# Turning attention probabilities on TensorE in two 64-row halves, with the value product placed in the same ring of banks

## The diff under test

Each turn of a block becomes two turns of half a block: rows 0 to 63 and rows 64 to 127 of the probabilities, each against a 64 x 64 identity, written to two different PSUM banks of 128 x 64 outputs. A step has four turns of eight blocks (16 half turns each) in place of eight turns of four. The banks now form two places of two banks, `(trA, trB)` and `(pv, trC)`; a turn takes one place, and the value product and the sum of parts take the place that is free at that time. Each copy out of PSUM still moves 128 x 512 elements, as eight pieces of 64 in place of four of 128; ScalarE still has five copies and VectorE three, in another order: ScalarE now does both exponentials and then all its copies. TensorE's order in a step becomes two scores, one turn, the value product, two scores, three turns.

```diff
-RING = 3
-VECTOR_FULLS = (0, 2, 4)
-SCALAR_FULLS = (1, 3, 5, 6, 7)
+HALF = P // 2
+TURNS = FULLS // 2
+TBLOCKS = NB * ROWS // TURNS
+VECTOR_FULLS = (2, 3, 5)
+SCALAR_FULLS = (0, 1, 4, 6, 7)
...
-        ring = (trA, trB, trC)
+        places = ((trA, trB), (pv, trC))
...
+        def turn_place(u, m):
+            return places[(u + (0, 1, 1, 0)[m]) % 2]
+
+        def product_place(u):
+            return places[(u + 1) % 2]
+
+        def turned_bank(u, j):
+            return turn_place(u, j // 2)[j % 2][:].rearrange("p (s t) -> p s t", t=HALF)
+
+        def half_of_turned(u, j):
+            c, m = divmod(j // 2, TURNS // ROWS)
+            at = c * P + j % 2 * HALF
+            return probT[:, u % 2, m * TBLOCKS:(m + 1) * TBLOCKS, at:at + HALF]
...
-                c, b = j // 4, j % 4 * 4
-                act.activation(
-                    probT[:, u % 2, b:b + 4, c * P:(c + 1) * P],
-                    ring[ring_index(u, j) % RING][:].rearrange("p (s t) -> p s t", t=P), ACT.Copy).then_inc(s_evA, 1)
+                act.activation(half_of_turned(u, j), turned_bank(u, j), ACT.Copy).then_inc(s_evA, 1)
...
                 if due(1):
                     exps(i, ROWS * (w - 1) + 1)
-                    copy_full(i, w - 1, 3)
                 if due(0):
                     exps(i, ROWS * w)
-                if due(1):
-                    copy_full(i, w - 1, 5)
-                    copy_full(i, w - 1, 6)
                 if due(PV_LAG):
                     copy_context(i, w - PV_LAG)
                 if due(1):
+                    copy_full(i, w - 1, 4)
+                    copy_full(i, w - 1, 6)
                     copy_full(i, w - 1, 7)
                 if due(0):
+                    copy_full(i, w, 0)
                     copy_full(i, w, 1)
...
                     copy_full(i, w - 1, 2)
+                    copy_full(i, w - 1, 3)
                 if due(SUM_LAG) and (w - SUM_LAG) % HG == 0:
                     copy_sum(i, (w - SUM_LAG) // HG)
-                if due(1):
-                    copy_full(i, w - 1, 4)
                 if due(0):
                     masked_min(i, UCH * w + 2)
+                if due(1):
+                    copy_full(i, w - 1, 5)
+                if due(0):
                     masked_min(i, UCH * w + 3)
-                    copy_full(i, w, 0)
...
-            def turn_probs(i, u, j):
...
-                for b in range(4):
-                    col = (j % 4 * 4 + b) * P
-                    mm = pe.transpose(dst[:, b * P:(b + 1) * P], prob[:, PLACE[t % PR], col:col + P], ident[:])
-                mm.then_inc(mine, 1)
+            def turn_probs(i, u, m):
...
+                place = turn_place(n, m)
+                for b in range(TBLOCKS):
+                    col = (at * TBLOCKS + b) * P
+                    for half in range(2):
+                        rows_of = slice(half * HALF, (half + 1) * HALF)
+                        mm = pe.transpose(place[half][:, b * HALF:(b + 1) * HALF],
+                                          prob[rows_of, PLACE[t % PR], col:col + P], ident[rows_of, rows_of])
+                        if b == TBLOCKS - 1:
+                            mm.then_inc(s_trD if 2 * m + half in VECTOR_FULLS else s_trA, 1)
...
                     scores(i, UCH * w)
+                    scores(i, UCH * w + 1)
                 if due(1):
                     turn_probs(i, w - 1, 1)
-                    turn_probs(i, w - 1, 2)
-                if due(0):
-                    scores(i, UCH * w + 1)
-                if due(1):
-                    turn_probs(i, w - 1, 3)
                 if due(PV_LAG):
                     context(i, w - PV_LAG)
                 if due(SUM_LAG) and (w - SUM_LAG) % HG == 0:
                     sum_parts(i, (w - SUM_LAG) // HG)
-                if due(1):
-                    turn_probs(i, w - 1, 4)
-                    turn_probs(i, w - 1, 5)
                 if due(0):
                     scores(i, UCH * w + 2)
-                if due(1):
-                    turn_probs(i, w - 1, 6)
-                if due(0):
                     scores(i, UCH * w + 3)
                 if due(1):
-                    turn_probs(i, w - 1, 7)
+                    turn_probs(i, w - 1, 2)
+                    turn_probs(i, w - 1, 3)
                 if due(0):
                     turn_probs(i, w, 0)
```

More of the change, by code:

```diff
@@ L310, in wait, with sum_at @@
             eng.wait_ge(s, value)
[L312 to L347, removed]
+        def turn_place(u, m):
[8 more added lines that the diff above has]
+            return probT[:, u % 2, m * TBLOCKS:(m + 1) * TBLOCKS, at:at + HALF]
+        def sum_at(v):
+            return min(HG * (v + 1), NPAIR * H - 1)
         block = ctx.enter_context(nc.Block())
@@ L906, in copy_context @@
                     wait(act, s_sum, i * (BU // HG) + u // HG)
-                act.activation(cpart[:, u % CR, :], pv[:, 0:PAIR], ACT.Copy).then_inc(s_ctx, 1)
+                act.activation(cpart[:, u % CR, :], product_place(u)[0][:, 0:PAIR], ACT.Copy).then_inc(s_ctx, 1)
             def step(i, w, first, over):
@@ L937, in _ @@
             high(7, 1)
+            copy_full(0, 0, 0)
             copy_full(0, 0, 1)
@@ L1109, in copy_full @@
                 wait(dve, s_trD, (i * BU + u) * len(VECTOR_FULLS) + at + 1)
[L1110 to L1113, removed]
+                dve.tensor_copy(half_of_turned(u, j), turned_bank(u, j)).then_inc(s_evD, 1)
             def masked_min(i, n):
@@ L1140, in copy_sum @@
                 wait(dve, s_cst[v % 2], 16 * (i * (BU // HG // 2) + v // 2))
-                dve.tensor_copy(csum[:, v % 2, :], ring[sum_index(v) % RING][:, 0:PAIR]).then_inc(s_sumc, 1)
+                at = sum_at(i * (BU // HG) + v)
+                dve.tensor_copy(csum[:, v % 2, :], product_place(at)[1][:, 0:PAIR]).then_inc(s_sumc, 1)
             def denominators(i, p):
@@ L1183, in _ @@
             low(7)
-            copy_full(0, 0, 0)
             for w in range(1, BU):
@@ L1221, in middle @@
                 if g == 0:
-                    copy_full(TRIPS, -1, 4)
+                    copy_full(TRIPS, -1, 5)
                     denominators(TRIPS, -1)
@@ L1271, in _ @@
             copy_full(TRIPS, -1, 2)
+            copy_full(TRIPS, -1, 3)
             middle(0)
@@ L1388, in scores @@
                 mm.then_inc(s_qk, 1)
-            def turn_probs(i, u, j):
[L1391 to L1403, removed]
-                for b in range(4):
-                    col = (j % 4 * 4 + b) * P
-                    mm = pe.transpose(dst[:, b * P:(b + 1) * P], prob[:, PLACE[t % PR], col:col + P], ident[:])
-                mm.then_inc(mine, 1)
+            def turn_probs(i, u, m):
+                n = i * BU + u
+                c, at = divmod(m, TURNS // ROWS)
+                t = ROWS * n + c
+                if n == 0 and m == 0:
+                    pe.wait_ge(s_tc, len(STEPS) * DC)
+                elif n == 0 and m == 1:
+                    pe.wait_ge(s_lo, len(STEPS) * DC)
+                elif m == 0:
+                    pe.wait_ge(s_evA, len(SCALAR_FULLS) * (n - 1) + 1 + SCALAR_FULLS.index(4))
+                    pe.wait_ge(s_evD, len(VECTOR_FULLS) * (n - 1) + 1 + VECTOR_FULLS.index(5))
+                elif m == 1:
+                    pe.wait_ge(s_evA, len(SCALAR_FULLS) * (n - 1) + 1 + SCALAR_FULLS.index(7))
+                elif m == 2:
+                    pe.wait_ge(s_evD, len(VECTOR_FULLS) * n + 1 + VECTOR_FULLS.index(3))
+                elif n >= 1:
+                    pe.wait_ge(s_ctx, n)
+                    wait(pe, s_sumc, (n - 1) // HG)
+                if m % (TURNS // ROWS) == 0:
+                    pe.wait_ge(s_exp, t + 1)
+                place = turn_place(n, m)
[7 more added lines that the diff above has]
+                            mm.then_inc(s_trD if 2 * m + half in VECTOR_FULLS else s_trA, 1)
@@ L1409, in context @@
             def context(i, u):
                 h = u % H
-                wait(pe, s_evD, (i * BU + u + 1) * len(VECTOR_FULLS))
-                wait(pe, s_evA, (i * BU + u + 1) * len(SCALAR_FULLS))
-                wait(pe, s_ctx, i * BU + u)
+                n = i * BU + u
+                over = 0 if n == NPAIR * H - 1 else 2
+                pe.wait_ge(s_evD, (n + 1) * len(VECTOR_FULLS))
+                pe.wait_ge(s_evA, (n + 1) * len(SCALAR_FULLS) + over)
+                dst = product_place(n)[0]
@@ L1417, in context @@
                         sblk = HG * k + j
-                        mm = pe.matmul(pv[HD * j:HD * (j + 1), 0:PAIR], vals[:, sblk, h * HD:(h + 1) * HD],
+                        mm = pe.matmul(dst[HD * j:HD * (j + 1), 0:PAIR], vals[:, sblk, h * HD:(h + 1) * HD],
                                        probT[:, u % 2, sblk, :], start=(k == 0), stop=(k == NB // HG - 1))
@@ L1422, in sum_parts @@
             def sum_parts(i, v):
[L1424 to L1430, removed]
+                v = i * (BU // HG) + v
+                pe.wait_ge(s_ctx, HG * (v + 1))
```

(5 more changed lines are left out.)

## The program it belongs to

```python
logits = jnp.einsum('thd,shd->hts', q, k)             # 8 x 2048 x 2048
logits = jnp.where(edge_mask[None] != 0, logits, NEG)
probs = jax.nn.softmax(logits, axis=-1)
ctx = jnp.einsum('hts,shd->thd', probs, v).reshape(T, D)
```

## Baseline

| | before |
|---|---|
| time, median of 3 runs | 672.9 us (671.53 to 672.93) |
| time of the profiled execution / its span | 671.25 / 669.5 us |
| TensorE matmul busy | 651.3 us (97%) |
| TensorE weight loads busy | 501.0 us (75%) |
| VectorE busy | 554.1 us (83%) |
| ScalarE busy | 526.2 us (79%) |
| GpSimd busy | 258.2 us (39%) |
| granted TensorE clock | 1.00 |

### Profiler output for the unedited kernel

How to read it: one execution, slowest core, us unless ns; L and a number is a source line. 1 busy time by engine, 2 the same in 40 slices (tenths; PEclk the granted TensorE clock), 3 DMA queues, 4 the chain that set the end, 5 groups by cost and what they waited for, 6 DMA issues and landing times.

```text
span 669.5 us, 14919 instructions
## 1 busy us (share of the span) xinstructions
PE 651.3 (97%) x5625; PEld 501.0 (75%) x5625; DVE 554.1 (83%) x1036; ACT 526.2 (79%) x802; POOL 258.2 (39%) x388
## 2 busy tenths in 40 slices
PE   5999999999999999999999999999999998999998
PEld 3565677777777777777777777777777776789887
DVE  6998788888888888888988888888889888766733
ACT  3666789999899998999899998999999975443541
POOL 3585065026305601640362056026305651622511
PEclk9999999999999999999999999999999999999999
DMA  9988810610060033006001500420080222220110
GB/s 310 342 193 214 296 31 9 186 14 1 9 190 9 9 129 71 1 10 190 9 2 42 156 10 10 158 41 2 10 296 12 65 72 56 80 94 19 45 64 32
DMA packets 55600, 58.45 MB, mean 87 GB/s; under 512 B 19533, under 2 KB 46954, under 8 KB 53354
## 3 DMA queue, kind: packets, MB, share of 16 engines
q1 hardware_dynamic: 55530, 57.50, 29.7%
HBM read 42.74 MB, written 8.46 MB: 76 GB/s over the span
## 4 chain that ended last, share of the span: by engine, by line
PE 90%; DVE 3%; POOL 2%; ACT 1%; issue 1%; DMA 1%; SPq 1%; DVEq 0%; POOLq 0%
PE score L1385 18%; PE pv L1418 18%; PE trB L1406 12%; PE trC L1406 12%; PE trA L1406 11%; PE score L1515 2%; PE score L1336 1%; PE trA L1539 1%; PE trB L1539 1%; PE trA L1541 1%; PE trB L1541 1%; PE trA L1540 1%; PE trB L1540 1%; PE trA L1432 1%; PE pv L1539 1%
## 5 line engine op out<-in xcount | busy, mean ns | idle before, releaser
L1133 DVE CUSTOM_DVE_ANT_0 prob<-score,mask 128x1024 f32<-128x1024 f32 x256 | 302.4, 1218 | 24.2 <-PE score L1385 20.7
L882 ACT ACTIVATE prob<-prob,minrow 128x2048 f32<-128x2048 f32 x128 | 256.3, 2002 | 4.3 <-POOL minrow L755 2.2
L1385 PE MATMUL score<-kst,qst 128*128 128x512 f32 x512 | 183.0, 439 | 0.5 <-DMA qst<-parts_scr 0.5
L755 POOL TENSOR_SCALAR minrow<-minhalf 128x1 f32<-128x1 f32 x128 | 36.9, 288 | 298.5 <-DVE minhalf L1133 259.7
L688 POOL TENSOR_SCALAR mask<-mask 128x256 f32<-128x256 int32 x112 | 120.7, 1077 | 8.9
L1418 PE MATMUL pv<-probT,vals 128*32 128x256 f32 x2048 | 123.8, 382 | 0.0
L1406 PE MATMUL trB<-ident,prob 128*128 128x128 f32 x704 | 107.8, 276 | 1.4 <-ACT prob L882 0.9
L1406 PE MATMUL trC<-ident,prob 128*128 128x128 f32 x704 | 107.0, 274 | 0.6 <-DVE probT L1111 0.3
L1406 PEld LDWEIGHTS trB<-ident,prob 128*128 128x128 f32 x704 | 82.4, 140 | 28.0 <-issue 8.7
L1406 PEld LDWEIGHTS trC<-ident,prob 128*128 128x128 f32 x704 | 83.0, 140 | 20.6 <-ACT prob L882 6.2
L1406 PE MATMUL trA<-ident,prob 128*128 128x128 f32 x640 | 96.9, 274 | 0.1
(11 more groups left out here) (154 smaller groups left out, 813.2 us busy)
## 6 DMA issues: line engine op xcount, KB each, us to landing
mask<-in_adj SPq DMA_DIRECT2D x8, 2048.0 KB, 9.4
qst<-parts_scr SPq DMA_DIRECT2D x28, 256.0 KB, 9.9
kst<-qst SPq DMA_DIRECT2D x48, 128.0 KB, 2.5
parts_scr<-mask SPq DMA_DIRECT2D x6, 512.0 KB, 5.7
ctx_scr<-csum SPq DMA_DIRECT2D x16, 128.0 KB, 2.0
mask<-in_L_gnn_W SPq DMA_DIRECT2D x2, 1024.0 KB, 6.5
htin<-in_L_gnn_h_target SPq DMA_DIRECT2D x4, 512.0 KB, 4.2
mask<-in_x SPq DMA_DIRECT2D x4, 512.0 KB, 4.1
```

The costliest lines, as they stand in the source:

```text
L755: pool.tensor_scalar(minrow[:, t % (MR // 2):t % (MR // 2) + 1], minhalf[:, 2 * t % MR:2 * t % MR + 1], minhalf[:, (2 * t + 1) % MR:(2 * t ...
L882: act.activation(a, a, ACT.Exp, bias=minrow[:, t % (MR // 2):t % (MR // 2) + 1], scale=-1.0, accum_out=denrow[:, p % 2, c, h:h + 1]).then_ ...
L1133: dve.tensor_tensor_reduce(out=prob[:, PLACE[t % PR], half * CH:(half + 1) * CH], in0=score[n % 2][:], in1=mask[:, p % 2, c, half * CH:(ha ...
L1385: mm = pe.matmul(score[n % 2][:, k * GT:(k + 1) * GT], qst[:, p % 2, h, c * P:(c + 1) * P], kst[:, h, at:at + GT], start=True, stop=True)
```

## A guess before measuring

TensorE bounds the attention at 7.51 us a step; with faster turns ScalarE's 6.83 us becomes the floor. Of at most 0.68 us a step (43 us), about 0.51 us remains, 33 us over 64 steps: 640 us, range 627 to 675 us.

## Timing with the edit

The kernel now needs 1.4% more time.

The changed kernel takes 681.0 us (median of 4 runs, 680.1 to 684.1) against 672.2 us: a ratio of 1.0137, with a 95% interval of 1.0111 to 1.0163. It is slower by 8.8 us. The profiled execution took 681.4 us, with a span of 679.6 us.

A forecast was written before the change was run, and what follows sets the result against it.

The forecast's parts named there:

- The halves run side by side and the turns take about 1.8 us a step: TensorE's turns: half turns in two row groups run together, so streaming halves from 3.66 to about 1.8 us a step.
- strongest way to the other side: TensorE's doubled weight loads run one after another at 117 ns: turns 7.5 us a step, about 918 us; chance of slower 0.23.
- TensorE then no longer sets the pace: Attention step: TensorE falls from 7.51 to about 5.7 us a step, so ScalarE sets the pace instead.
- ScalarE's own work of 6.83 us sets the step, and a quarter of the gain of 0.68 us is lost: Attention step: 7.36 us less 0.53 us wait leaves 6.83; at most 0.68 us saved, about 0.51 after new waits.
- The new order and places cost a quarter of the gain: Attention step: only two places for turned blocks and exponentials in a row lose a quarter of 0.68 us in waits.

## Looking back

### Why the prediction was wrong

It forecast 640 us, 33 us less; the time rose by 8.8 us. The main cause is a store that the change left as it was: once in each pair of target blocks, 2048 reciprocals of the softmax denominators go out in pieces of 4 bytes, and in the changed kernel, recorded by the profiler as in every run here, they cost 19.0 us. With that store alone put in rows of 64 bytes, the changed kernel takes 662.05 us, against 671.6 us of the kernel before in the same series, so the change itself is worth 9.5 us; the same edit in the kernel before changes nothing (671.4 us). The forecast gave a slower kernel a chance of 0.23, for weight loads that would not overlap; it became slower, but not for that reason.

- *The halves run side by side and the turns take about 1.8 us a step.* Right: 62 ns a block, 2.0 us a step. The Trainium skill, in TensorEngine Tiling (Array Packing), "Key Properties", says that different tiles can load weights and multiply in parallel; the trace agrees, with the halves' starts within 10 ns and their loads at most 10 ns apart. The forecast's strongest way to the other side, weight loads one after the other at 117 ns, did not come: a load of 128 columns for 64 rows still shows 138 ns, but the loads of one row group follow one another every 62 ns.
- *TensorE then no longer sets the pace.* Right: its share of the chain fell from 90% to 39%.
- *ScalarE's own work of 6.83 us sets the step, and a quarter of the gain of 0.68 us is lost.* This step failed: a busy engine was taken for the floor. With the store in rows the mean step went from 7.54 to 7.38 us, 0.16 us in place of the 0.51 us forecast. The step is set neither by TensorE nor by ScalarE alone, but by a loop of waits through four engines, as one step of the changed kernel reads: ScalarE's copy of the value product to the start of the two last turns of the step 0.41 us, these turns 1.14, the scores until VectorE's first minimum 0.87, two minima 2.30, GpSimd's joined minimum 0.58, the exponential 2.00, and the copy again: 7.30 us. A busy floor is reached only if no such loop is longer. Undoing the halves alone agrees with this, in one run: 0.58 us more for the two turns in the loop made the step 0.56 us longer, though the other two got slower too. That nothing else holds the step is not shown: putting the copy ahead of the exponential did not shorten the step (7.31 us), and in that kernel the next copy of turned blocks, behind the same exponential, holds TensorE in its place.
- *The new order and places cost a quarter of the gain.* Mis-sized too: with full turns in the new order and places the kernel took 693.9 us (one run), 22 us more than before, and the halves then gave back 32 us (to 662.05 us with the store in rows). So the order and places cost about two thirds of what the halves give.
- *What the forecast had no term for* is late signals. TensorE tells the other engines by semaphores that a turn or a score is done. In seven of the eight pairs of target blocks these signals come up to 4.1 us late, after the packets of the store in pieces of 4 bytes, and ScalarE and VectorE stand still. The long steps need the store: with rows they are gone. They need the halves as well: with full turns in the same order, places and store no step is long, though five signals still come up to 1.4 us late. The halves raise TensorE's matmuls from 5,625 to 7,673, with a weight load for each, and put them in two row groups. Which of the two matters, and where the signals are held, was not tried and stays open. Nor is it shown that the store does this by itself. Each run here, the timed ones too, was recorded, and beside these stores, and nowhere else, the recording loses events (22 signals and 41 of the store's 128 completion marks in the trace of the changed kernel, none with rows). That the recording of 2064 packets and of many TensorE instructions holds the signals is a rival that no run here excludes, and the 19.0 us may be smaller or absent without a profiler.

### What to carry to other kernels

When a change takes work from the engine that sets the pace, the new floor is not the next engine's busy time but the longest loop of waits from one step to the next; add up one loop through the engines' queues in their order before giving the gain a size. When a change to one group of work in that loop moves the step by as much, that supports the loop. And when a step that repeats is long only once in a while, look at what is common to these places, the small DMAs too: an item that cost nothing in the kernel before can cost more than the change brings. Count the trace's own records there as well: where some are missing, the recording may be part of what is measured.

### What the runs showed of the hardware

- In recorded runs of the changed kernel, a store of 8 KB in 2048 pieces of 4 bytes, most often sent within 1.3 us, showed its completion marks 3 to 9 us after the last piece, and TensorE's signals, but not those seen of VectorE and GpSimd, came up to 4.1 us late beside them. As 128 pieces of 64 bytes its marks came 0.1 to 1.0 us after the last piece, and no signal was late. Whether this is so without the profiler is open.
- Beside the store in pieces of 4 bytes the trace lost records, in each of the three kernels that have it: 22, 24 and 7 signals of the engines; beside the store in rows it lost none.
- Two turns of 64 rows in two row groups take 62 ns together, a full turn of 128 rows 108 ns (0.43 us for four).
- After two idle times of 3.50 and 3.66 us TensorE's granted clock was at 1.2 GHz, half its full 2.4 GHz, for 3.4 us, and the value products behind them took 3.35 and 3.34 us in place of 1.93 us.
